# One half of the second head group's k moved in front of the first transposed scores, in an attention layer on eight cores

### What does this kernel compute?

```python
# x: (8, 32, 32, 384) float32; 12 heads of 32, 20 group vectors a head
n = layernorm(x)
q, k, v = split(n @ W_qkv)                      # per head: 1024 x 32
attn = softmax(q @ k.T * 32 ** -0.5)
gw = softmax((q @ gp.T) / softplus(t))          # 1024 x 20
attn = attn * (gw @ gw.T)
attn = attn / (attn.sum(axis=query) + 1e-08)
x = x + (attn @ v) @ W_proj
t = layernorm(x)
out = x + gelu(t @ kron(c_fc_1, c_fc_2).T) @ kron(c_proj_1, c_proj_2).T
```

### Which lines change?

The first half of the second group's k (six matmuls, all pieces) is made in step 12, after tile 13's scores and ahead of the first transposed scores; step 12's other side work, the last two pieces of q, moves ahead of them too. It was made in steps 18 and 20, three pieces in each. The second half was made in steps 22 and 24, three pieces in each, and now has two pieces in each of steps 18, 20 and 22. The early turns that alternate between two banks become 8 instead of 6, so this half of k goes to the bank of the weighed values, and the first weighed values wait for four turns to be taken there instead of three.

```diff
--- before.py
+++ after.py
@@ -107,8 +107,9 @@
 
 SIDE = [
     ("v", 0, 0, over(0, 2)), ("g", 0, 0, (2,)), ("g", 0, 1, (4,)), ("v", 0, 1, over(3, 3)),
-    ("q", 1, 0, over(6, 3)), ("lse", 0, 0, (9,)), ("q", 1, 1, over(10, 3)), ("logit", 1, 0, (14,)), ("logit", 1, 1, (16,)),
-    ("lse", 1, 0, (17,)), ("k", 1, 0, every_other(18, 2)), ("k", 1, 1, every_other(22, 2)), ("lse", 2, 0, (25,)),
+    ("q", 1, 0, over(6, 3)), ("lse", 0, 0, (9,)), ("q", 1, 1, over(10, 3)),
+    ("k", 1, 0, over(12, 1)), ("logit", 1, 0, (14,)), ("logit", 1, 1, (16,)),
+    ("lse", 1, 0, (17,)), ("k", 1, 1, every_other(18, 3)), ("lse", 2, 0, (25,)),
     ("v", 1, 0, every_other(26, 3)), ("g", 1, 0, (32,)), ("lse", 3, 0, (33,)), ("g", 1, 1, (34,)),
     ("v", 1, 1, every_other(36, 3)), ("lse", 4, 0, (41,)), ("q", 2, 0, every_other(42, 2)),
     ("q", 2, 1, every_other(46, 2)), ("lse", 5, 0, (49,)), ("k", 2, 0, every_other(50, 2)),
@@ -127,7 +128,7 @@
 
 GW_EXP, GW_ADD, GW_SUM, GW_NORM = (1, 18, 61), (None, 19, 62), (2, 21, 64), (3, 22, 65)
 
-FILL_TURNS = 6
+FILL_TURNS = 8
 
 SPLIT_FROM = {("q", 2): 48, ("k", 2): 52}
 
@@ -984,6 +985,12 @@
                 if piece == pieces - 1:
                     mm.then_inc(side_mm, 1)
 
+            def side_of(s):
+                for turn, (what, g, part, at) in enumerate(SIDE):
+                    for piece, its_step in enumerate(at):
+                        if its_step == s:
+                            side(turn, what, g, part, piece, len(at))
+
             def scores(s):
                 hd, t = divmod(s, TT)
                 g, h = divmod(hd, HG)
@@ -1076,6 +1083,8 @@
                 if scores_first(s):
                     for tile in s_at(s):
                         scores(tile)
+                if s == FILL:
+                    side_of(s)
                 if 0 <= j + 1 < TILES:
                     transposed(j + 1)
                 if not scores_first(s):
@@ -1088,10 +1097,8 @@
                 if j % AV_RUN == 0 and AV_RUN <= j <= TILES:
                     for tile in range(j - AV_RUN, j):
                         weigh_values(tile)
-                for turn, (what, g, part, at) in enumerate(SIDE):
-                    for piece, its_step in enumerate(at):
-                        if its_step == s:
-                            side(turn, what, g, part, piece, len(at))
+                if s != FILL:
+                    side_of(s)
 
             def project(t):
```

### What did one profiled run look like?

One profiled execution on the slowest core, in us unless ns is written; L12 is line 12 of the kernel. 1 busy time (PEld: TensorE's weight loads), 2 busy tenths in 40 slices (PEclk: granted clock), 3 DMA queues, 4 the chain that ended last, 5 costly groups with the idle time before them and its releaser, 6 DMA issues.

```text
span 328.4 us, 6249 instructions; the slowest of 8 cores (325.0 to 328.4 us)
## 1 busy us (share of the span) xinstructions
PE 312.4 (95%) x2035; PEld 205.0 (62%) x2035; DVE 274.4 (84%) x519; ACT 254.7 (78%) x395; POOL 175.0 (53%) x394
## 2 busy tenths in 40 slices
PE   5999899999999999999999999999999999999895
PEld 5887775575766657576756665756656555554572
DVE  3659889988999999889889899899999996666953
ACT  1245699798889989888988989899998996652682
POOL 5457754577664765348566656744533545551400
PEclk9999799999999999999999999999999999999999
DMA  6784866142037341710600834157022040000013
GB/s 168 176 252 97 223 158 146 32 110 54 3 89 167 80 97 38 170 40 1 147 14 1 185 75 99 27 115 170 12 65 50 4 106 10 16 0 14 1 50 144
DMA packets 14434, 27.99 MB, mean 85 GB/s; under 512 B 4418, under 2 KB 9186, under 8 KB 14402
## 3 DMA queue, kind: packets, MB, share of 16 engines
q1 hardware_dynamic: 13346, 26.16, 33.0%
q10 hardware_dynamic: 1056, 1.43, 1.6%
HBM read 5.44 MB, written 1.57 MB: 21 GB/s over the span
## 4 chain that ended last, share of the span: by engine, by line
PE 69%; DVE 13%; ACT 9%; issue 6%; DMA 2%; POOL 0%; SPq 0%; DVEq 0%; ACTq 0%; POOLq 0%
PE ps L1068 12%; PE ps L1038 11%; PE ps L1019 11%; PE ps L1000 11%; DVE neg_s L1314 6%; PE ps L944 5%; PE ps L952 4%; ACT neg_s L811 4%; DVE attn L1328 3%; PE ps L887 2%; PE ps L1136 2%; PE ps L1148 2%; ACT attn L800 2%; DMA y<-x 2%; PE ps L979 2%
## 5 line engine op out<-in xcount | busy, mean ns | idle before, releaser
L1328 DVE CUSTOM_DVE_ANT_0 attn<-ps,attn 128x1024 f32<-128x1024 f32 x96 | 117.2, 1221 | 26.4 <-PE ps L1038 23.5
L811 ACT ACTIVATE neg_s<-neg_s,neg_max 128x1024 f32<-128x1024 f32 x96 | 110.5, 1151 | 24.1 <-DVE neg_s L1314 21.8
L1314 DVE TENSOR_SCALAR_CACHE_REDUCE neg_s<-ps 128x1024 f32<-128x1024 f32 x96 | 116.3, 1215 | 1.0 <-PE ps L1000 0.8
L800 ACT ACTIVATE attn<-ps 128x1024 f32<-128x1024 f32 x96 | 97.6, 1016 | 9.4 <-PE ps L1019 8.9
L637 POOL TENSOR_TENSOR crec<-csum,minus_one 128x1 f32<-128x1 f32 x95 | 52.3, 550 | 67.1 <-DVE csum L1328 66.9
L1038 PE MATMUL ps<-gb_st,ga_st 96*128 96x512 f32 x192 | 70.7, 449 | 0.4 <-DVE csum L1328 0.3
L1000 PE MATMUL ps<-k_st,q_st 96*128 96x512 f32 x192 | 65.8, 426 | 3.9 <-DVE neg_s L1314 3.6
L1019 PE MATMUL ps<-q_st,k_st 98*128 98x512 f32 x192 | 62.8, 408 | 2.1 <-DVE csum L1328 1.5
L1068 PE MATMUL ps<-attn,vc 128*32 128x256 f32 x768 | 51.9, 385 | 0.2 <-POOL vc L646 0.2
L1000 PEld LDWEIGHTS ps<-k_st,q_st 96*128 96x128 f32 x192 | 31.7, 190 | 25.0 <-DVE neg_s L1314 21.1
L1019 PEld LDWEIGHTS ps<-q_st,k_st 98*128 98x128 f32 x192 | 33.7, 189 | 18.2 <-ACT attn L800 9.4
(11 more groups left out here) (131 smaller groups left out, 336.1 us busy)
## 6 DMA issues: line engine op xcount, KB each, us to landing
ga_st<-g_hi SPq DMA_DIRECT2D x24, 128.0 KB, 2.3
gb_st<-g_hi SPq DMA_DIRECT2D x24, 128.0 KB, 2.3
k_st<-k_hi SPq DMA_DIRECT2D x23, 128.0 KB, 2.3
q_st<-q_hi SPq DMA_DIRECT2D x22, 128.0 KB, 2.3
k_st<-k_lo SPq DMA_DIRECT2D x12, 128.0 KB, 2.4
ga_st<-g_lo SPq DMA_DIRECT2D x12, 128.0 KB, 2.3
gb_st<-g_lo SPq DMA_DIRECT2D x12, 128.0 KB, 2.3
attn_t<-o_s SPq DMA_DIRECT2D x47, 32.0 KB, 1.8
```

Of the source, the lines that this page charges most:

```text
L800: act.activation(attn[:, j % RING, :], wide(st_bank(j)), ACT.Exp).then_inc(st_exp, 1)
L811: act.activation(neg_s[:, s % COPIES, :], neg_s[:, s % COPIES, :], ACT.Exp, bias=neg_max[:, s:s + 1], scale=-1.0, accum_out=row_sum[:, s:s ...
L1314: dve.tensor_scalar(neg_s[:, s % COPIES, :], wide(s_bank(s)), -1.0, 3.4e38, ALU.mult, ALU.min, accum_out=neg_max[:, s:s + 1]).then_inc(s_m ...
L1328: dve.tensor_tensor_reduce(a, wide(gg_bank(j)), a, 1.0, 1e-8, ALU.mult, ALU.add, csum[:, j:j + 1]).then_inc(a_ok, 1)
```

### What were the times without the change?

| | us |
|---|---|
| median of 2 runs | 331.84 (330.17 to 333.50) |
| the profiled execution | 330.15 |
| its span on the slowest core | 328.4 |
| cores | 325.0 to 328.4 |
| TensorE, VectorE, ScalarE, GpSimd busy | 312.4, 274.4, 254.7, 175.0 |

### What was expected?

VectorE and ScalarE were taken to set the pace before step 12, VectorE to stay full until 64.8 us, then TensorE to limit. +3.2 - 1.9 = +1.3 us gave 333.0 us, between 330.3 and 335.6 us in 8 of 10 cases.

### Did it help?

New time over old: 1.0135, so slower.

| | before | with the change |
|---|---|---|
| median, us | 331.19 | 335.94 |
| lowest, us | 329.96 | 334.05 |
| span of the slowest core in the profile, us | 328.4 | 335.8 |

The ratio is 1.0135, 95% interval 1.0102 to 1.0168: slower by 1.35%, about 4.5 us, where +1.3 us was forecast.

The account below looks back on a forecast made before the run.

Parts of the forecast that it names:

- +1.3 us, and all later steps shift by it: Whole kernel: +3.2 us late in step 12 less 1.9 us returned by step 24, 0.4%, carried unchanged through all later steps.
- The sum up to step 24: Steps 12 to 24: second exp and product 3.0 to 3.5 us late, 1.7 to 2.1 us coming back, net +1.3 us.
- late start: Step 12: first transposed scores about 2.9 us later, near 52.0 us, behind the added k and q matmuls.
- the slack that was read as 0.6 us: Step 12: ScalarE had some 0.6 us of slack, so its first exp comes about 2.4 us late.
- The strongest way to the other side: Delay partly made up in steps with logits, TensorE's time fully returned: 331 us, about 0.8 us below before; no separate chance.
- TensorE's 2.2 us: Twelve k matmul instructions added in step 12 cost 2.2 us of TensorE, which steps 18 to 24 could give back.
- the 0.74 us: Before step 12's transposed scores: TensorE waits 0.74 us for tile 13's scores; the moved matmuls do not fill it.

### Why was the prediction wrong?

**The main cause: a reordered DMA queue.** The measured loss is 1.35%, about 4.5 us. The change finished the second half of the second group's k (heads 4 to 7) earlier, and thereby moved the DMAs that stack head 4's part of it into place, which wait for GpSimd's last split of it, ahead of the DMAs that bring in the logs of head 2's row sums. Both stand in SyncE's queue, and TensorE needs the logs for the transposed scores of step 28. With the stacking put back behind the logs, and nothing else changed, the kernel ran at 1.0046 (1.0008 to 1.0083) of the kernel before instead of 1.0135: some 0.9 points, or 2.9 us, are the queue, known to about half a point. On one core the copies went out at 90.93 us and not at 85.16, of which 1.2 us is what the core was late by then, and on all eight cores the transposed scores of step 28 idled 1.3 to 1.5 us for them. From VectorE's product of tile 13 to that of tile 20, a stretch with this wait in it, every core took 17.6 to 17.7 us before. With the change it took 19.2 to 19.3 us on the four cores whose clock stayed up behind the wait, and 20.5 to 21.0 us on the four whose granted clock also fell to 1.2 GHz there. With the queue put back it was 17.6 to 17.7 us again on all eight.

**"+1.3 us, and all later steps shift by it" is the step that failed.** The forecast took the work on TensorE, VectorE and ScalarE and followed it to step 24, and then supposed that nothing new would happen. It did not ask what an earlier finished k does to the order in which the DMAs are issued, though that order is computed from the same table of steps. With the queue put back the step holds: on a core at full clock the delay was the same, to 0.05 us, from the product of tile 12 to that of tile 30.

**The sum up to step 24 came near, with a late start that was sized too small.** The first transposed scores were forecast 2.9 us late, the first exponential behind them 2.4 us late, the second product of VectorE 3.0 to 3.5 us late, 1.7 to 2.1 us of it given back by step 24, together +1.3 us. Measured from the start of tile 13's scores, on the core of the kernel before from which the forecast was read (core 4) and on cores of the kernel with the queue put back that kept their full clock: the transposed scores came 0.57 and 3.83 us after it (3.26 us late), the first exponential 1.64 and 4.69 us (3.05 us late, so the slack that was read as 0.6 us was 0.2), the second product 5.21 and 8.76 us (3.55 us late), and tile 13's product, past step 24, 39.10 and 40.87 us (1.77 us late). So 1.8 us came back, as forecast, and the net was 1.8 and not 1.3 us on this core. The cores of the kernel before lie up to 0.4 us apart here (tile 13's product 39.09 to 39.51 us after those scores, without the one core whose clock fell near 48 us), and against the slowest of these the delay was 1.36 us.

**The clock was left out.** On five of eight cores the granted clock fell to 1.2 GHz near 54 us and stayed there some 7 to 10 us, where the kernel before had one such fall, of 3.4 us, on one core near 48 us. From the first product to tile 13's product the five cores that fell took 37.6 to 38.7 us, and the three that did not 35.1 us. The fall follows two idles of 0.64 and 0.52 us in steps 13 and 14, of which the first is longer by the late start (0.17 and 0.32 us on two cores before) and the second was about there before (0.50 and 0.41 us). With the group weights of two tiles computed twice there, into the same place, no core of 16 fell, against 8 of 16 with the same burst of matmuls and without the filling; so the burst alone does not bring the fall. The mean clocks of the executions that the ratios use say the same: with the queue put back, 15 of 56 cores had a mean clock of 0.991 or below, and 1 of 72 with the doubled group weights besides. In the time this is the smaller part: 0.36 points between 1.0046 and 1.001, and 0.23 between 1.0135 and 1.0112, with intervals that overlap. By the Trainium skill's page "TensorE: Matmul & The Clock Gate", section "A second HAM failure mode: psum-queue depth-cycling", there is a kernel in which frequent short idles between groups of matmuls made the clock go to and fro. This case's traces agree in that short idles, of 0.64 and 0.52 us, stood ahead of the fall; the clock fell once there and did not go to and fro.

**The strongest way to the other side** was that ScalarE and VectorE make up part of the delay and all of TensorE's 2.2 us come back, for a time a shade below before. It did not come: on the core that the forecast was read from the delay stayed at 3.55 us to tile 5's product, and 1.8 us came back in steps 19 to 25.

**What the place in front was worth.** The transposed scores released ScalarE and VectorE, the two engines that set the pace there, and TensorE had no idle in front of them that the k could fill, because tile 13's scores hold the 0.74 us. With the q and k work behind them and the queue put back, the kernel took 330.96 us, ratio 1.0024 (0.998 to 1.0067). There, on one core at full clock, the second product was 2.3 us late and tile 13's 0.2 us: what step 12 loses, steps 18 to 24 give back. So the idea gained nothing in the best form that was run, and cost 1.35% as it was made.

**How the loss divides.** On cores that kept their full clock the median span was 325.8 us before and 329.1 us with the change, 3.3 us more. Of this the queue is 1.8 us (327.3 us with it put back; 1.65 us with the side work behind), the place in front 1.0 to 1.1 us (329.1 against 328.0 us, 327.3 against 326.35 us), and all the rest of the change about 0.5 us (326.35 against 325.8 us). The 1.2 us that are left of the 4.5 us are then the lower clock, an estimate, as the numbers come from several sets of executions. Both the wait in step 28 and the late start have their part in it: cores with a mean clock of 0.991 or below are 30 of 88 with the change and 7 of 168 before. How these 1.2 us divide between the two is not settled, as which cores fall differs from execution to execution.

### What carries over to other kernels?

Where the order of DMA issues is computed from the schedule of the compute, compare that order before and after any move: a transfer that waits for its source holds back all behind it, and finishing something earlier can put it in front of something urgent. Work moved into a gap must stand where the gap is, and not in front of the instruction that releases the engines that set the pace. And look at the granted clock of every core after a move that leaves TensorE with longer idles, even of half a microsecond: here the fall behind them cost a core 2.5 to 3.5 us by tile 13's product.

### What did the runs show of the hardware?

- A wait of 1.3 to 1.5 us in an otherwise full stretch was followed by a fall to 1.2 GHz of 3.4 us on some cores and by none on others in the same execution. In the three traced executions with this wait 13 of 24 cores fell behind it (4, 4 and 5 of 8), and in the four without it none of 32 fell between 90 and 105 us. With the group weights doubled alone, the five cores that fell took 20.5 to 20.8 us from tile 13 to tile 20 and the others 19.2 to 19.3 us, 1.2 to 1.5 us less.
- Four of the five cores that had gone through the lower clock between 53 and 66 us showed the later wait (1.29 us on core 0) without a second fall; the fifth (core 1) fell again at 100 us.
- Two idles of 0.64 and 0.52 us within 4 us came ahead of a fall that lasted some 7 to 10 us on 8 of 16 cores; at 0.19 us and none, 0 of 16.
